# Cross-attention of 16 sequences: rows of maxima issued by ScalarE, the last projection block by block, two kinds of loads issued by GpSimd

### What is the reference?

```python
text, ip = ctx[:, :77], ctx[:, 77:]                  # x is (16, 256, 320), ctx is (16, 120, 512)
q, k_text, v_text = x @ Wq, text @ Wk, text @ Wv
ip_k, ip_v = ip @ Wk_ip, ip @ Wv_ip
text_out = softmax(q_h @ k_h.T * scale) @ v_h        # by head
text_probs = softmax(q @ k_text.T * scale)           # over all channels
sem = ((text_probs @ text) @ ip.T) * scale
ip_probs = softmax(q_h @ ip_k_h.T * scale + 0.5 * sem) * spatial_mask
out = (text_out + ip_probs @ ip_v_h) @ Wout + bout + x
```

### What was edited?

ScalarE issues the transfer of the maxima's rows right after its own copy. The split of the maxima is done in two parts, heads 0 to 15 at step 7 and heads 16 to 19 at the end. The loads of the next queries' inputs (xT) and of the values are issued by GpSimd, at the same steps of its own program: the queries' after `hidden(i - 1, 0)`. The last pair's projection runs block by block into four banks, and its output is stored in four transfers. The second half of the next to last projection, and its store, come earlier in iteration 8. The diff, cut:

```diff
-            def maxima_rows(p):
-                need(sp, mT_done, p + 1)
-                sp.dma_start(qpack[p % 2][R_MAX:R_ALL, :, :], mT_sb[:, :]).then_inc(d_mrow, 16)
...
+            def store(p):
+
+                if p < PAIRS - 1:
+                    need(sp, o_done, TILES * (p + 1))
+                    sp.dma_start(out[p], xr_sb).then_inc(d_out, 16)
+                    return
+                for t in range(2):
+                    for u in range(2):
+                        need(sp, o_done, TILES * p + 2 * t + u + 1)
+                        sp.dma_start(out[p, :, 2 * u + t], xr_sb[:, 2 * u + t, :]).then_inc(d_out, 16)
...
                     need(sp, st_mm, 20 * (i - 1))
+                    need(sp, sq_mm, UNITS * i)
                     pack_queries(i, 2, range(0, 3))
...
+                if fin and i == PAIRS:
+                    store(i - 2)
...
                 if old:
                     regroup(i - 1, 1)
-                if cur:
-                    maxima_rows(i)
-                if fin:
-                    need(sp, o_done, TILES * (i - 1))
-                    sp.dma_start(out[i - 2], xr_sb).then_inc(d_out, 16)
+                if fin and i != PAIRS:
+                    store(i - 2)
...
             def maxima_T(p):
-                need(pe, m_split, p + 1)
+                need(pe, m_split, 2 * p + 2)
...
+            def project_last(p):
+
+                need(pe, d_wout, 16)
+                need(pe, o_done, TILES * p)
+                for kb in range(5):
+                    if kb % 2 == 0:
+                        need(pe, hs_done, 3 * p + kb // 2 + 1)
+                    for t in range(2):
+                        for u in range(2):
+                            half = slice(64 * u, 64 * (u + 1))
+                            mm = pe.matmul((PJ, SQ)[t][u][:, 0:C], hs[p % 2][half, kb, P * t:P * (t + 1)], wout_sb[half, kb, :],
+                                           start=(kb == 0), stop=(kb == 4))
+                            if kb == 4:
+                                mm.then_inc(o_mm, 1)
...
-                    if fin and s == 4:
+                    if fin and old and s == 4:
                         project(i - 2, 0)
+                    if i == PAIRS and s == 6:
+                        project(i - 2, 1)
...
                     maxima_T(i)
-                if fin:
+                if fin and cur:
                     project(i - 2, 1)
+                elif fin and not old:
+                    project_last(i - 2)
...
-            def load_values(p):
-
-                need(act, pv_mm, 5 * (p - 1))
...
-            def load_queries(p):
-                need(act, q_mm, 3 * p)
-                act.dma_start(xT_sb[:], xT[p]).then_inc(d_xT, 16)
...
                 act.activation(mT_sb[:, :], SQ[0].bitcast(BF16)[0:4 * H, 0:Q2], ACT.Copy).then_inc(mT_done, 1)
+                act.wait_ge(mT_done, p + 1)
+                need(act, st_mm, 20 * (p - 1))
+                act.dma_start(qpack[p % 2][R_MAX:R_ALL, :, :], mT_sb[:, :]).then_inc(d_mrow, 16)
...
-                    if i + 2 < PAIRS and s == 6:
-                        load_queries(i + 2)
-                    if cur and i >= 2 and s == 7:
-                        load_values(i)
...
-                if i == 0:
-                    for slot in range(4):
-                        act.wait_ge(d_vw[slot], 16 * (5 if slot < 2 else 3))
-                    load_values(0)
-                    load_values(1)
...
-            def split_maxima(p):
-                whole = m_neg[:, :, :, :].rearrange("p k t h -> p t k h")
-                dve.wait_ge(sq_max, UNITS * (p + 1))
+            def split_maxima(p, last):
+
+                heads, units = (slice(16, H), UNITS) if last else (slice(0, 16), 8)
+                whole = m_neg[:, :, :, heads].rearrange("p k t h -> p t k h")
+                dve.wait_ge(sq_max, UNITS * p + units)
                 need(dve, mT_mm, p)
-                dve.tensor_copy(m_parts[:, :, 0], whole).then_inc(m_hi, 1)
-                dve.wait_ge(m_hi, p + 1)
-                dve.tensor_tensor(m_parts[:, :, 1], whole, m_parts[:, :, 0], ALU.subtract).then_inc(m_split, 1)
+                dve.tensor_copy(m_parts[:, :, 0, :, heads], whole).then_inc(m_hi, 1)
+                dve.wait_ge(m_hi, 2 * p + 1 + last)
+                dve.tensor_tensor(m_parts[:, :, 1, :, heads], whole, m_parts[:, :, 0, :, heads], ALU.subtract).then_inc(m_split, 1)
...
+                    b = SQ[u] if p == PAIRS - 1 and t == 1 else PJ[u]
...
+                    if i == PAIRS and s == 6:
+                        output(i - 2, 1)
                     if cur:
                         row_max(i, s)
+                    if cur and s == 7:
+                        split_maxima(i, 0)
...
                 if cur:
-                    split_maxima(i)
+                    split_maxima(i, 1)
...
+            def load_values(p):
+
+                need(pool, pv_mm, 5 * (p - 1))
+                b, there = 2 * p, v_sb[p % 2]
+                pool.dma_start(there[0][0:T, :], vt_d[T * b:T * (b + 1)]).then_inc(d_v[p % 2], 16)
+                pool.dma_start(there[1][N:TOK, :], vt_d[T * (b + 1):T * (b + 2)]).then_inc(d_v[p % 2], 16)
+                pool.dma_start(there[0][T:T + 48, :], vi_d[N * b:N * b + 48]).then_inc(d_v[p % 2], 16)
+                pool.dma_start(there[1][0:32, :], vi_d[N * (b + 1):N * (b + 1) + 32]).then_inc(d_v[p % 2], 16)
+                pool.dma_start(there[1][32:N, :], vi_d[N * (b + 1) + 32:N * (b + 2)]).then_inc(d_v[p % 2], 16)
+
+            def load_queries(p):
+                need(pool, q_mm, 3 * p)
+                pool.dma_start(xT_sb[:], xT[p]).then_inc(d_xT, 16)
...
                         hidden(i - 1, 0)
+                    if i + 2 < PAIRS and s == 6:
+                        load_queries(i + 2)
+                    if cur and i >= 2 and s == 7:
+                        load_values(i)
                 if nxt:
                     sem_lower(i + 1)
+                if i == 0:
+                    for slot in range(4):
+                        pool.wait_ge(d_vw[slot], 16 * (5 if slot < 2 else 3))
+                    load_values(0)
+                    load_values(1)
```

More of the change, by code:

```diff
@@ L301, in iteration @@
                     pack_queries(i + 1, 1)
+                if fin and i == PAIRS:
+                    store(i - 2)
                 if old:
                     regroup(i - 1, 1)
-                if cur:
-                    maxima_rows(i)
-                if fin:
-                    need(sp, o_done, TILES * (i - 1))
-                    sp.dma_start(out[i - 2], xr_sb).then_inc(d_out, 16)
+                if fin and i != PAIRS:
+                    store(i - 2)
             for i in range(PAIRS + 2):
                 iteration(i)
-            sp.wait_ge(d_out, 16 * PAIRS)
+            sp.wait_ge(d_out, 16 * (PAIRS - 1 + TILES))
         @block.tensor
@@ L744, in _ @@
                         q_middle(0, c)
-                    load_queries(1)
                     load_tokens(2)
@@ L855, in row_max @@
                 if r == 0:
-                    need(dve, m_split, p)
+                    need(dve, m_split, 2 * p)
                 b = SQ2[:, :].rearrange("p (j h t) -> p j h t", j=2, t=LH)
@@ L884, in output @@
                     tile = 2 * u + t
+                    b = SQ[u] if p == PAIRS - 1 and t == 1 else PJ[u]
                     dve.wait_ge(xb_done, TILES * p + tile + 1)
                     dve.wait_ge(o_mm, TILES * p + 2 * t + u + 1)
-                    dve.tensor_tensor(xr_sb[:, tile, :], PJ[u][:, 0:C], xr_sb[:, tile, :], ALU.add).then_inc(o_done, 1)
+                    dve.tensor_tensor(xr_sb[:, tile, :], b[:, 0:C], xr_sb[:, tile, :], ALU.add).then_inc(o_done, 1)
             dve.memset(sempack[2][:, :], 0.0).then_inc(warm, 1)
@@ L980, in _ @@
                         q_lower(0, c)
+                    load_queries(1)
                 elif item == "S":
```

### What does the profiler show before the change?

The page is one execution under the profiler, slowest core; times in us unless marked ns, Lnnn a source line. Parts: engine busy times, 40 slices in busy tenths (PEclk is TensorE's granted clock), DMA queues, the critical chain, the costliest instruction groups (busy, mean ns, idle before and its releaser), DMA issues.

```text
span 472.1 us, 10696 instructions
## 1 busy us (share of the span) xinstructions
PE 422.1 (89%) x4328; PEld 266.8 (57%) x4328; DVE 192.2 (41%) x341; ACT 202.0 (43%) x373; POOL 125.1 (26%) x131
## 2 busy tenths in 40 slices
PE   7799999999799869989999999799889959889855
PEld 3789697775366346546654664455456526544333
DVE  0223342223255336735654654367336623631111
ACT  2314432222357435635554464457335714553710
POOL 0404331000100362118034411623070314224232
PEclk9989999999799989999999999999979998997979
DMA  8999693543618953994798399629944993242141
GB/s 306 340 210 118 154 134 65 179 159 122 153 26 165 186 119 71 217 192 125 114 234 190 90 207 166 200 71 219 192 121 83 163 206 86 68 155 70 46 178 56
DMA packets 65108, 70.28 MB, mean 149 GB/s; under 512 B 26962, under 2 KB 53234, under 8 KB 64922
## 3 DMA queue, kind: packets, MB, share of 16 engines
q1 hardware_dynamic: 48740, 47.61, 49.5%
q10 hardware_dynamic: 16320, 22.00, 16.1%
HBM read 25.01 MB, written 10.16 MB: 74 GB/s over the span
## 4 chain that ended last, share of the span: by engine, by line
PE 78%; issue 6%; DVE 4%; ACT 4%; ACTq 4%; DMA 2%; POOL 1%; DVEq 0%; SPq 0%
PE PJ L542 10%; PE SQ L461 8%; PE NZ L505 8%; PE ST L488 7%; PE NU L520 6%; PE PJ L326 5%; PE ST L492 5%; PE NU L403 4%; PE NZ L403 4%; PE PJ L418 3%; PE PJ L341 3%; PE ST L360 3%; PE SQ L465 2%; PE PJ L331 2%; ACT space L720 2%
## 5 line engine op out<-in xcount | busy, mean ns | idle before, releaser
L863 DVE TENSOR_REDUCE m_neg<-SQ 128x8 f32<-128x616 f32 (+1 forms) x160 | 97.5, 651 | 91.5 <-PE SQ L465 91.5
L720 ACT ACTIVATE space<-ST 120x512 f32<-120x512 f32 x160 | 86.7, 594 | 71.5 <-PE ST L492 71.0
L965 POOL TENSOR_TENSOR space<-space,mask_sb 128x512 f32<-128x512 f32 (+1 forms) x24 | 26.2, 1091 | 214.3 <-DMA space<-space 214.3
L488 PE MATMUL ST<-qpack,kpack 101*128 101x256 bf16 x320 | 52.3, 287 | 22.8 <-issue 19.5
L461 PEld LDWEIGHTS SQ<-kpack,qpack 96*128 96x128 bf16 x640 | 42.4, 99 | 30.7 <-issue 23.0
L461 PE MATMUL SQ<-kpack,qpack 96*128 96x120 bf16 x640 | 55.6, 221 | 1.9 <-DVE m_neg L863 1.8
L542 PE MATMUL PJ<-wout_sb,space 64*128 64x320 f32 x320 | 49.0, 451 | 6.7 <-POOL space L968 5.5
L488 PEld LDWEIGHTS ST<-qpack,kpack 101*128 101x128 bf16 x320 | 29.1, 101 | 34.8 <-issue 26.3
L505 PE MATMUL NZ<-space,cfs 120*32 120x256 f32 x640 | 43.7, 391 | 0.7 <-ACT space L720 0.7
L520 PE MATMUL NU<-space,v_sb 120*32 120x256 f32 x640 | 42.7, 385 | 0.0
L542 PEld LDWEIGHTS PJ<-wout_sb,space 64*128 64x128 f32 x320 | 30.8, 193 | 20.1 <-POOL space L968 6.0
(11 more groups left out here) (68 smaller groups left out, 490.2 us busy)
## 6 DMA issues: line engine op xcount, KB each, us to landing
qpack<-q SPq DMA_DIRECT2D x96, 128.0 KB, 5.5
space<-space SPq DMA_DIRECT2D x32, 256.0 KB, 5.8
kpack<-kp SPq DMA_DIRECT2D x96, 60.0 KB, 3.6
xT_sb<-xT ACTq DMA_DIRECT2D x7, 768.0 KB, 6.8
space<-xr SPq DMA_DIRECT2D x8, 640.0 KB, 4.2
out<-space SPq DMA_DIRECT2D x8, 640.0 KB, 8.4
v_sb<-vt_d ACTq DMA_DIRECT2D x16, 192.5 KB
qpack<-q SPq DMA_DIRECT2D x96, 32.0 KB, 4.5
```

Of the source, the lines that this page charges most:

```text
L488: pe.matmul(ST[u][:, S * j:S * (j + 1)], kflat[p % 2][:, at:at + P], qpack[p % 2][:, h, S * u:S * (u + 1)], start=(j == 0), stop=False, sk ...
L720: act.activation(pt[s % 4][u], ST[u][0:TOK, :], ACT.Exp).then_inc(exped, 1)
L863: done = dve.tensor_reduce(there, b[:, :, :, t0:t1], AX_X, ALU.max, negate=True)
```

### What were the times without the change?

| what | before |
|---|---|
| time, median of 3 runs | 470.71 us (470.57 to 471.66) |
| the profiled execution, its time and span | 473.91 us, 472.1 us |
| PE, DVE, ACT, POOL busy | 422.1, 192.2, 202.0, 125.1 us |
| DMA engines, mean rate | 149 GB/s, 70.28 MB in all |
| xT_sb<-xT, 768 KB, issue to landing (median) | 6.8 us |
| ten issues of the values' loads on ACT after iteration 0 | from 118.74 to 124.44 us |

### What did the forecast say?

TensorE was taken to bound the kernel, busy 422.1 us of 472.1 us, so only its idle time could be won. The terms, 8 + 1 + 5 + 1 - 5 = 10 us, gave 460.7 us; predicted 460.5 us, range 450 to 471 us.

### Faster or slower?

Change in run time: +1.0%.

The changed kernel takes 477.64 us (median of 20 runs, 470.91 to 485.02); the kernel before, in the same comparison, 471.99 us (20 runs, 465.38 to 478.16). The ratio is 1.0104, with a 95% interval of 1.0076 to 1.0131: about 1% slower, and outside the range that was forecast. The profiled execution of the kernel before (473.91 us) was above its median, so the two profiles, 472.1 and 474.0 us long, lie closer together than the times do.

The account below looks back on a forecast made before the run.

Parts of the forecast that it names:

- The maxima's rows would land well before the columns ask: Start of an iteration: issued from ScalarE's queue, the rows land before the columns need them; about 8 us of 14.5 us won.
- The inputs' load comes late, 5 us lost: Start of iteration 2: GpSimd issues the load after a late hidden block, so columns start some 5 us later; 5 us lost.
- strongest way to end slower: Every iteration: inputs' load late by some 4 us, 24 us for six loads against 15 us won; 480 us; slower 0.15.
- The end, 5 us: Kernel's end: last-projection matmuls leave the path behind the last hidden block, 4.4 us, and a smaller last store, 0.6 us.
- ScalarE free of ten issues after iteration 0, 1 us: After iteration 0: ten issues taken off ScalarE give perhaps 1 us, as GpSimd's lower query parts then stand behind them.
- The shorter last split, 1 us: Split of the maxima at the start of an iteration: its shorter last part gains 1 us.

### Why was the prediction wrong?

**The main cause.** At the turn of an iteration, around the transposition of the maxima, the DMA engines are full (over 90% busy in the kernel before). Among what moves there are the two transfers of 256 KB that regroup the numerators, and a whole chain hangs on them: the hidden block on GpSimd, the next queries' lower part behind it, VectorE's remainder and the text logits on TensorE. The change put two more kinds of transfers in front of them or beside them: the inputs' load (768 KB, issued 0.2 to 2.7 us before the transposition instead of 9.2 to 10.0 us) together with the values' loads, and the maxima's rows (80 KB, issued before the regrouping instead of after it). The regrouping took 11.0 us to land instead of 7.8 us (means of four turns), and iterations 3 to 5 grew by 9.7 us together. Moving only the loads to GpSimd made the kernel before slower by 2.7% (ratio 1.0148 to 1.0398), with a landing of 10.1 us; moving only the maxima's rows made it slower by 1.3% (1.0034 to 1.0227), with 10.2 us. The costs don't add, since both delay the same landing: together they and the gains at the end gave 1.0%. With the inputs' load ahead of the hidden block the changed kernel took 0.998 of the time before, and with the maxima's rows also back behind the regrouping 0.9869 (0.9781 to 0.9958), with a landing of 7.1 us.

**The maxima's rows would land well before the columns ask, worth 8 us of the 14.5 us that the columns waited outside iteration 2: wrong, and the step that failed.** Outside iteration 2 that wait rose from 14.5 us to 17.6 us; in iteration 2 it went from 5.02 us to nothing, where PE waited for the inputs instead. The transfer was taken to be late because of SyncE's queue. On ScalarE's queue it was issued earlier, but the columns did not start earlier: at the turn after iteration 3 it was issued 0.62 us after the start of ScalarE's copy, against 2.67 us before, and the columns started 12.5 us after the copy, against 10.8 us. In the packet records of the trace its first packet moves at 250.4 us, 5.6 us after the issue at 244.79 us, and its last at 255.8 us. At the last turn, where less else moves (the DMA engines are 30% busy from there to the end), its last packet moved 3.7 us after the issue at 424.65 us. Leaving SyncE's queue thus didn't free it from what was under way at the turn. The step also had no term for what the transfer takes from the others: with the inputs' load out of the way the columns' wait did fall, from 19.5 us to 9.5 us, and the waits of PE for VectorE's remainders, which hang on the regrouping, took the gain back (10.1 us before the text logits, none there in the kernel before).

What holds the first packet is open. Full engines shared in turn would not explain it alone: with only the maxima's rows moved to ScalarE, SyncE's queue moved 864 packets in the 5.3 us between the issue (248.3 us) and the first packet of the rows.

**Queues are not engines.** The Trainium skill, in "DMA: Bandwidth & Descriptors", section "Issuing engines are not separate DMA queues", says that transfers issued by different engines run on the same 16 DMA engines and interleave. This trace agrees as far as GpSimd's and SyncE's queues go: in 15 us around the start of iteration 4, GpSimd's queue holds 41.1% of the engines' time and SyncE's share falls from 91.2% to 56.8%.

**The inputs' load comes late, 5 us lost: right mechanism, wrong size and wrong place.** The forecast counted it once, as a wait of PE at the start of iteration 2. There PE did wait 4.71 us for the load; iteration 2 took 45.96 us, as before, since the columns' wait of 5.02 us was gone. The direct waits for the load are 5.6 us in all. The larger part is indirect: the load came late in every iteration and took the DMA engines from the regrouping. The forecast's strongest way to end slower had the load late in every iteration, but priced it as a wait for the load itself, 24 us, and 480 us in all; that this lies near the measured 477.64 us is luck. GpSimd as the issuer isn't at fault: with the load still on GpSimd but ahead of the hidden block the loss was gone.

**The end, 5 us: right.** The last stretch, from the last transposition to the end, shrank by 4.1 us, and the bias add sets its end, as forecast: it ends at 469.84 us and the last sum at 470.37 us. In the three other kernels without the projection block by block the stretch took 54.1 to 56.2 us, in the three others with it 47.3 to 50.2 us.

**ScalarE free of ten issues after iteration 0, 1 us: not shown.** Iteration 1 took 3.6 us less, but 2.6 us of that is PE's own time: it was busy 32.80 us instead of 35.39 us, at a mean granted clock of 1.00 instead of 0.91. At a clock of 1.00 iteration 1 took 35.0 to 36.0 us in the four kernels with the loads on GpSimd, and 36.1 us in the one that left these issues on ScalarE.

**The shorter last split, 1 us:** not tried by itself.

So of 15 us of gains in the forecast's sum the end came, 4.1 us, and the start took 3.6 us less, mostly by the clock; the 8 us in the waits and the 5 us of loss became a loss of 9.7 us in iterations 3 to 5. Of that, 6.6 us are idle time of PE. The rest is PE's own time, nearly all in iterations 3 and 4, with a mean granted clock of 0.96 instead of 1.00. The text logits of iteration 3 show it in the timeline: 48 matmuls, which took 1.85 us at the full clock (2.4 GHz) in iteration 5, take 3.09 us after an idle stretch. The granted clock is at its lower level (1.2 GHz) from 215.68 to 219.09 us.

```profile
215.43 3.09 PE L425 MATMUL PJ<-kp,q 128*128 128x77 bf16 x48 [2.47 <-DVE q_rest L821]
```

Left open: the values' loads, which GpSimd issues late in all four kernels with the loads there, were not moved ahead by themselves. They stood late in the fastest kernel too. The changed kernel was not run with the maxima's rows alone put back.

### What carries over to other kernels?

Before a transfer is moved to another queue or issuer, ask what lands at that time and who waits for it: where the DMA engines were over 90% busy here, the change's earlier issue of the maxima's rows left their wait about as long (19.5 and 17.6 us), and each transfer that went ahead delayed the one that work waited for. Keep the transfer on the chain first and bulk loads well away from it; a load put behind a wait in an engine's program is issued when that wait ends, not at the step where it stands. A wait that "another queue will shorten" is best checked by exchanging two issues in one queue: here that alone cost 2%.

### What did the runs show of the hardware?

The maxima's rows, eighty packets of 1 KB, delayed the two transfers of 256 KB of the regrouping by 1.3 us when they went ahead in the same queue and by 2.4 us from ScalarE's queue (landing 9.1 and 10.2 us instead of 7.8 us, means of four turns). The packet records hint at why: the transfer of the maxima's rows on ScalarE's queue, which goes to four partitions, ends with 4 packets of 4 bytes, where the load of xT, on that queue in the kernel before, ends with 16. So it seems to run on four engines, 20 packets each, and a transfer spread over all 16 would have to wait for the slowest. The trace doesn't name the engines, and no run tried another shape. The Trainium skill, in "DMA: Bandwidth & Descriptors", section "Why a DMA increments its semaphore by 16 and not by 1", says that each engine that takes part closes with one write to the semaphore, and that a transfer uses the largest number of engines, up to 16, that divides the slowest dimension of both its patterns; for 80 and 4 partitions that is 4, and the 4 closing packets agree.

Queues that competed shared the engines' time unequally. For 244.8 to 250.3 us of the changed kernel, right after the inputs' and values' loads, the view of the queues reads:

```profile
q0 software_dynamic: 256, 1.12, 78.1%
q1 hardware_dynamic: 229, 0.21, 21.3%
```

GpSimd's queue moved 256 packets of 4.4 KB on the mean, and SyncE's 229 of 0.9 KB. Large packets in one queue were thus a heavy neighbour for small ones in another. The nearly equal numbers of packets are no rule: in 198.2 to 204.2 us of the same kernel GpSimd's queue moved 278 and SyncE's 601. A transfer on ScalarE's queue had no share at all at first: at the six turns at the end of iterations 1 to 6 of the changed kernel the first packet of the maxima's rows moved 4.5 to 6.9 us after their issue, at the last turn 1.9 us after it.
